# The radix digit taken from PSUM in one operation, and the even accumulator read back whole

### What is the reference?

```python
x = x + 0.5 * ffn(layernorm(x)); x = x + attn(layernorm(x)); x = x + 0.5 * ffn(layernorm(x))

def ffn(x):                                   # T = 2048, E = 8, cap = 256
    xn = x * rsqrt(mean(x * x) + EPS) * norm_weight
    probs = softmax(xn @ router_w.T + router_b)
    gates, idx = top_k(probs.T, cap)
    ye = gelu(xn[idx] @ fc1_w.T + fc1_b) @ fc2_w.T + fc2_b
    out = zeros.at[idx].add(ye * gates)
    gate_sums = zeros.at[idx].add(gates)
    return out / max(gate_sums, 1e-9)

def attn(x):                                  # b = 4, t = 512, c = 128
    q, v = split(x @ attn_W + attn_b)
    n = 1
    while n < t:                              # 9 steps
        prev = concat([identity * n rows, q[:, :t - n]])
        f = concat([prev, q]) @ freq_W + freq_b
        z = concat([sin(f), cos(f)]) @ out_W + out_b
        q = z / (max(abs(z)) + 1e-6)
        n *= 2
    return (q * v) @ proj_W + proj_b
```

### What does the change do?

In a radix round, ACT now makes the negated candidate itself and hands over its raw sum of signs; DVE's comparison takes in the factor and the offset. The partition of digit zero no longer counts in the matmul (`same` times `later`), so a float operation of DVE gives the next candidate straight from PSUM in the first five rounds. The matmul's result alternates between two banks. The even accumulator is read back whole, then the odd one. POOL adds no longer; DVE makes all additions, after the first feed-forward those of even batches 2 and 3 behind the first half's normalisation.

```diff
@@ -55,7 +55,7 @@
 CF = {}
 for _name, _width in (("ident", P), ("below", P), ("same", P), ("tile_of", TILES), ("slot", CAP), ("part", CT),
-                      ("half", CT), ("parity", 2), ("third", 3), ("right", 1), ("base", 2)):
+                      ("half", CT), ("parity", 2), ("third", 3), ("right", 1), ("base", 2), ("step", 7), ("later", 1)):
     CF[_name] = (sum(w for _, w in CF.values()), _width)
 CF_WIDTH = sum(w for _, w in CF.values())
...
@@ -77,6 +77,8 @@
     f[:, at["right"]] = 0.5 * np.pi
     f[:, at["third"]] = (p % NF)[:, None] == np.arange(3)[None]
     f[:, at["base"]] = (g * P)[:, None] * f[:, at["parity"]]
+    f[:, at["step"]] = g[:, None] * 2.0 ** np.array(SHIFTS)[None]
+    f[:, at["later"]] = (g > 0)[:, None]
     i = np.zeros((P, 2 * DIGITS + 1 + LOW), np.int32)
     for d, s in enumerate(SHIFTS):
         i[:, d] = g << s
...
@@ -155,7 +157,9 @@
         prob_odd = sb("prob_odd", [P, SIGN_TILES, EXPERTS], I32)
         signs = sb("signs", [P, SIGN_TILES * P], BF16)
         sign_sum = sb("sign_sum", [P, 1])
-        needed = sb("needed", [P, 1])
+        passing_more = sb("passing_more", [P, 1])
+        found = sb("found", [P, 1])
+        cand_from = sb("cand_from", [P, 1])
         cand_low = sb("cand_low", [P, LOW], I32)
         low_reached = sb("low_reached", [P, LOW, P], BF16)
         low_cnt = sb("low_cnt", [P, LOW])
...
@@ -371,14 +374,11 @@
                 sp.wait_ge(f["acc0"], acc_done(EXPERTS // 2))
-                read_back(0, 0)
-                read_back(0, 1)
+                for b in range(BATCHES):
+                    read_back(0, b)
                 sp.wait_ge(f["acc1"], acc_done(EXPERTS // 2))
-                read_back(1, 0)
-                read_back(1, 1)
-                for b in (2, 3):
-                    read_back(0, b)
+                for b in range(BATCHES):
                     read_back(1, b)
             for b in range(BATCHES):
                 tiles = slice(b * TPB, (b + 1) * TPB)
...
@@ -456,13 +456,6 @@
                     gather(f, k, e)
                 for e in range(EXPERTS):
                     scatter(f, k, e)
-                for b in (2, 3):
-                    tiles = slice(b * TPB, (b + 1) * TPB)
-                    pool.wait_ge(f[f"back0_{b}"], 16)
-                    pool.wait_ge(f[f"back1_{b}"], 16)
-                    nc.gpsimd.tensor_tensor(acc_sb[:, 1, tiles, :], acc_sb[:, 0, tiles, :], acc_sb[:, 1, tiles, :],
-                                            ALU.add).then_inc(f["summed"], 1)
         @block.scalar
...
@@ -516,12 +509,12 @@
                 act.wait_ge(f["cand_ps"], BATCHES)
                 for d in range(DIGITS):
-                    act.wait_ge(f["cand_neg"], d + 1)
-                    chain.link(nc.scalar.activation(
+                    act.wait_ge(f["cand"], d + 1)
+                    chain.link(nc.scalar.activation(cand_neg[:, :], cand[:, :].bitcast(F32), ACT.Copy,
+                                                    scale=-SIGN_SCALE))
+                    nc.scalar.activation(
                         signs[:, :], quad[:, :, :].rearrange("p a b -> p (a b)")[:, own_tiles * P:TOKENS], ACT.Sign,
-                        bias=cand_neg[:, 0:1], scale=SIGN_SCALE, accum_out=sign_sum[:, :]))
-                    nc.scalar.activation(needed[:, :], sign_sum[:, :], ACT.Copy, scale=-0.5,
-                                         bias=float(CAP - SIGN_TILES * P / 2)).then_inc(f["needed"], 1)
+                        bias=cand_neg[:, 0:1], scale=SIGN_SCALE, accum_out=sign_sum[:, :]).then_inc(f["signed"], 1)
                 act.wait_ge(f["prob_ps"], 1)
                 nc.scalar.activation(prob_t[:, :], bank[0][:, 0:P], ACT.Copy).then_inc(f["prob_t"], 1)
...
@@ -700,37 +693,43 @@
                     softmax(k, half)
-                link(nc.vector.memset(prefix[:, :], 0))
+                chain.mark(nc.vector.memset(found[:, :], 0.0))
+                nc.vector.tensor_copy(cand[:, :], ci[:, 0:1]).then_inc(f["cand"], 1)
                 dve.wait_ge(f["cand_ps"], own_tiles // TPB)
-                link(nc.vector.tensor_tensor(cand[:, :], prefix[:, :], ci[:, 0:1], ALU.bitwise_or))
                 for d in range(DIGITS):
-                    nc.vector.tensor_scalar(cand_neg[:, :], cand[:, :].bitcast(F32), -SIGN_SCALE, None, ALU.mult)\
-                        .then_inc(f["cand_neg"], 1)
-                    chain.mark(nc.vector.tensor_scalar(
+                    dve.wait_ge(f["cand"], d + 1)
+                    link(nc.vector.tensor_scalar(
                         compared[:, :], quad[:, :, :].rearrange("p a b -> p (a b)")[:, 0:own_tiles * P],
                         cand[:, :].bitcast(F32), None, ALU.is_ge, ALU.add, accum_out=passing[:, :]))
+                    link(nc.vector.tensor_scalar(passing_more[:, :], passing[:, :],
+                                                 float(SIGN_TILES * P / 2 - CAP), None, ALU.add))
+                    dve.wait_ge(f["signed"], d + 1)
+                    nc.vector.scalar_tensor_tensor(enough[:, :], sign_sum[:, :], -0.5, passing_more[:, :],
+                                                   ALU.mult, ALU.is_le).then_inc(f["enough"], 1)
                     if d:
-                        chain.mark(nc.vector.scalar_tensor_tensor(
-                            prefix[:, :], digit[:, :], ci[:, DIGITS + d - 1:DIGITS + d], prefix[:, :],
+                        link(nc.vector.scalar_tensor_tensor(
+                            found[:, :], bank[3 - 2 * (d % 2)][:, 0:1], float(2 ** SHIFTS[d - 1]),
+                            found[:, :], ALU.mult, ALU.add))
+                    if d < DIGITS - 2:
+                        link(nc.vector.tensor_tensor(cand_from[:, :], found[:, :], const("step")[:, d + 1:d + 2],
+                                                     ALU.add))
+                    dve.wait_ge(f["digit_ps"], d + 1)
+                    count = bank[1 + 2 * (d % 2)][:, 0:1]
+                    if d < DIGITS - 2:
+                        nc.vector.scalar_tensor_tensor(cand[:, :], count, float(2 ** SHIFTS[d]), cand_from[:, :],
+                                                       ALU.mult, ALU.add).then_inc(f["cand"], 1)
+                    elif d < DIGITS - 1:
+                        link(nc.vector.scalar_tensor_tensor(prefix[:, :], count, float(2 ** SHIFTS[d]), found[:, :],
+                                                            ALU.mult, ALU.add))
+                        nc.vector.tensor_tensor(cand[:, :], prefix[:, :], ci[:, d + 1:d + 2], ALU.bitwise_or)\
+                            .then_inc(f["cand"], 1)
+                    else:
+                        link(nc.vector.tensor_copy(digit[:, :], count))
+                        link(nc.vector.scalar_tensor_tensor(
+                            prefix[:, :], digit[:, :], ci[:, DIGITS + d:DIGITS + d + 1], prefix[:, :],
                             ALU.logical_shift_left, ALU.bitwise_or))
-                    chain.wait()
-                    dve.wait_ge(f["needed"], d + 1)
-                    nc.vector.tensor_scalar(enough[:, :], passing[:, :], needed[:, :], None, ALU.is_ge)\
-                        .then_inc(f["enough"], 1)
-                    last = d == DIGITS - 1
-                    if not last:
-                        link(nc.vector.tensor_tensor(cand[:, :], prefix[:, :], ci[:, d + 1:d + 2], ALU.bitwise_or))
-                    dve.wait_ge(f["digit_ps"], d + 1)
-                    link(nc.vector.tensor_scalar(digit[:, :], bank[1][:, 0:1], -1.0, 0.0, ALU.add, ALU.max))
-                    shift = ci[:, DIGITS + d:DIGITS + d + 1]
-                    found = prefix if last else cand
-                    link(nc.vector.scalar_tensor_tensor(found[:, :], digit[:, :], shift, found[:, :],
-                                                        ALU.logical_shift_left, ALU.bitwise_or))
                 link(nc.vector.tensor_tensor(cand_low[:, :], prefix[:, 0:1].to_broadcast([P, LOW]),
                                              ci[:, 2 * DIGITS + 1:2 * DIGITS + 1 + LOW], ALU.bitwise_or))
...
@@ -837,20 +836,17 @@
                         chain.mark(ins)
                 return ins
-            def residual_ahead(k):
-                for b in range(2):
+            def residual_ahead(k, batches):
+                for b in batches:
                     dve.wait_ge(ffn[k][f"back0_{b}"], 16)
                     chain.mark(add_gated(b, 0))
             def residual(k, b):
                 f = ffn[k]
-                if b < 2:
-                    dve.wait_ge(f[f"back1_{b}"], 16)
-                    chain.wait()
-                else:
-                    dve.wait_ge(f["summed"], b - 1)
+                dve.wait_ge(f[f"back1_{b}"], 16)
+                chain.wait()
                 add_gated(b, 1).then_inc(f["res"], 1)
                 dve.wait_ge(f["res"], b + 1)
...
@@ -864,17 +860,19 @@
                 ffn_norm(0, half)
             dve.wait_ge(s_const, 16 * 5)
```

(15 more changed lines are left out.)

### Where does the old version spend its time?

The page is one execution under the profiler, slowest core; times in us unless marked ns, Lnnn a source line. Parts: engine busy times, 40 slices in busy tenths (PEclk is TensorE's granted clock), DMA queues, the critical chain, the costliest instruction groups (busy, mean ns, idle before and its releaser), DMA issues.

```text
span 353.4 us, 5471 instructions
## 1 busy us (share of the span) xinstructions
PE 223.0 (63%) x1760; PEld 171.1 (48%) x1760; DVE 215.8 (61%) x786; ACT 164.0 (46%) x367; POOL 93.9 (27%) x91
## 2 busy tenths in 40 slices
PE   0970033999400779999999999986820218999000
PEld 0860032899300336666666666665720116998000
DVE  5747774233228918888888888899457681233053
ACT  2644402534200587887778887833555132433000
POOL 2245006778842000000000000000000027778802
PEclk9999999999955699999999999996555555999655
DMA  6999201223455000000000000000220002223484
GB/s 189 360 317 394 98 1 41 55 56 37 35 102 161 1 2 0 2 2 2 2 0 2 2 2 0 2 3 0 64 63 0 1 14 59 55 42 34 57 213 131
DMA packets 25767, 22.97 MB, mean 65 GB/s; under 512 B 3088, under 2 KB 23312, under 8 KB 25232
## 3 DMA queue, kind: packets, MB, share of 16 engines
q1 hardware_dynamic: 20432, 14.14, 12.9%
q0 software_dynamic: 5312, 8.52, 11.2%
HBM read 13.09 MB, written 9.57 MB: 64 GB/s over the span
## 4 chain that ended last, share of the span: by engine, by line
PE 41%; DVE 21%; POOL 14%; issue 10%; ACT 7%; DMA 6%; SPq 0%; DVEq 0%; POOLq 0%
POOL acc L446 9%; PE quad L1090 6%; PE bank L1146 5%; PE quad L1129 5%; PE pair L1129 5%; POOL taken L434 4%; ACT signs L520 4%; PE quad L1093 4%; PE pair L972 3%; PE quad L1042 3%; DVE stats L625 2%; DMA acc<-y_gated,token_i 2%; DVE xres L834 2%; DMA acc_sb<-acc 2%; PE bank L962 2%
## 5 line engine op out<-in xcount | busy, mean ns | idle before, releaser
L434 POOL DMA_INDIRECT taken<-rows,token_i x32 | 30.6, 955 | 205.7 <-DVE token_i L794 196.6
L446 POOL DMA_INDIRECT acc<-y_gated,token_i x32 | 45.3, 1415 | 9.8 <-issue 9.4
L544 ACT ACTIVATE hidden<-quad,weights 128x256 f32<-128x256 f32 x64 | 26.9, 471 | 41.7 <-PE quad L1042 41.3
L962 PE MATMUL bank<-cf,normed 128*128 128x128 f32 x48 | 11.0, 400 | 39.0 <-DVE normed L656 38.9
L1042 PE MATMUL quad<-taken_t,weights 128*128 128x256 f32 x128 | 34.2, 415 | 1.8 <-DVE taken_t L805 1.8
L1056 PEld LDWEIGHTS pair<-weights,hidden 128*128 128x128 f32 x256 | 30.8, 192 | 0.7
L1056 PE MATMUL pair<-weights,hidden 128*128 128x128 f32 x256 | 30.8, 275 | 0.0
L834 DVE SCALAR_TENSOR_TENSOR xres<-acc_sb,gate_sum,xres 128x128 f32<-128x128 f32 x48 | 14.5, 368 | 26.2 <-DMA acc_sb<-acc 23.2
L813 DVE TENSOR_TENSOR y_sum<-pair,fc_bias 128x256 f32<-128x256 f32 x16 | 6.8, 425 | 37.4 <-PE pair L1056 37.4
L475 ACT ACTIVATE normed<-xres,shift_by,newton 128x128 f32<-128x128 f32 x24 | 9.9, 483 | 40.2 <-DVE shift_by L649 40.2
L1042 PEld LDWEIGHTS quad<-taken_t,weights 128*128 128x128 f32 x128 | 25.3, 209 | 6.5 <-DVE taken_t L805 3.2
(11 more groups left out here) (153 smaller groups left out, 475.2 us busy)
## 6 DMA issues: line engine op xcount, KB each, us to landing
weights<-in_blob SPq DMA_DIRECT2D x8, 514.0 KB, 8.6
acc<-acc_sb POOLq DMA_DIRECT2D x4, 1024.0 KB, 8.1
acc_sb<-acc SPq DMA_DIRECT2D x16, 256.0 KB, 4.0
rows<-normed SPq DMA_DIRECT2D x4, 544.0 KB, 3.9
xres<-in_x SPq DMA_DIRECT2D x4, 256.0 KB, 3.4
out<-xres SPq DMA_DIRECT2D x4, 256.0 KB, 3.3
fc_bias<-in_fc_b SPq DMA_DIRECT2D x1, 512.0 KB, 5.9
taken<-rows,token_i POOLq DMA_INDIRECT x32, 2.5
```

The lines of the kernel that those rows point to most:

```text
L434: nc.gpsimd.indirect_dma_start(out=taken[:, e, c, :], out_offset=None, in_=rows_dram[k], in_offset=bass.IndirectOffsetOnAxis(ap=token_i[:, ...
L446: nc.gpsimd.indirect_dma_start(out=acc_dram[k][e % 2], out_offset=bass.IndirectOffsetOnAxis(ap=token_i[:, n:n + 1], axis=0), in_=y_gated[: ...
L544: ins = nc.scalar.activation(hidden[:, e % 2, ft, :], quad[:, 2 * (e % 2) + half, t * CAP:(t + 1) * CAP], ACT.Gelu, bias=weights[:, e, FF ...
L962: ins = nc.tensor.transpose(bank[b % 2][:, t * P:(t + 1) * P], normed[:, b * TPB + t, 0:C], ident)
```

### How long did it take before?

| what | value |
|---|---|
| time, median of 3 runs | 355.98 us (355.45 to 356.03) |
| profiled execution: its own time | 355.18 us |
| profiled execution: its span | 353.4 us |
| PE busy | 223.0 us (63%) |
| DVE busy | 215.8 us (61%) |
| ACT busy | 164.0 us (46%) |
| POOL busy | 93.9 us (27%) |
| read-backs `acc_sb<-acc`, 256 KB each, x16 | 4.0 us from issue to landing (median) |
| stores `out<-xres`, 256 KB each, x4 | 3.3 us from issue to landing (median) |
| chain that ended last | PE 41%, DVE 21%, POOL 14%, issue 10%, ACT 7%, DMA 6% |

### Did it help?

Run time went down by 1.5%.

The kernel now takes 350.39 us (median of 4 runs, 349.70 to 351.23) where the one before takes 356.00. The ratio is 0.9847, with a 95% interval of 0.9826 to 0.9869: 5.5 us less by the ratio. The profiled execution took 351.23 us by its own time, the slowest of the four, with a span of 349.4 us; the one before took 355.18 with a span of 353.4. The two traces are therefore 4.0 us apart, less than the medians.

A forecast was written before the change was run, and what follows sets the result against it. Serial chains in three stages, not engines' total work, were taken to set the pace: 355.98 - 3.8 (radix rounds) - 4.1 (end) + 1.2 (before attention) = 349.3 us, range 347.0 to 352.0 us.

The forecast's parts named there:

- ring of the radix search: Radix search: a serial chain of small steps through ACT, PE and DVE, not an engine's total work, sets the pace.
- The radix rounds: Both feed-forward layers: dropping `needed` and `digit` saves 2.0 us each, 4.0 us, or 3.8 us in the sum.
- The 0.2 us set aside for the two added additions: Radix rounds: the two added additions just fit beside PE's round trip, which may cost 0.2 us.
- The end of the kernel: After the last scatter: additions end earlier, last store follows as before, 4.6 us less; scatter delayed 0.5 us, so 4.1 us.
- Between the first feed-forward and attention: Between layer one and attention: DVE's chain costs 0.8 us net, the scatter's delay another 0.4 us; 1.2 us lost.
- 1.5 us given back by POOL: Between layer one and attention: without POOL's additions, DVE's small operations get back 1.5 us.
- 2.3 us for eight more additions of DVE: Before attention: eight additions of batches 2 and 3 enter DVE's chain ahead of the second half, costing 2.3 us.
- 0.4 us for a later scatter: Between layer one and attention: the scatter's delay costs another 0.4 us.
- the way to a slower kernel: Attention: PE's start moves against its granted clock, which stays low longer, over 7 us, about 357 us; slower: chance 0.02.

### Why the direction and the size came out nearly as forecast, and where two terms missed

The forecast was 349.3 us, and 350.39 were measured, inside its range of 347.0 to 352.0 and 5.6 us under the kernel before where 6.7 had been forecast. That the sum is so near is in part luck. The gain of the radix rounds was put too low and the loss ahead of attention far too low, and these two errors work against each other. The gain at the end came near its forecast only with 1.3 us that the forecast did not have.

The main cause of the faster time is the shorter ring of the radix search. With its rounds alone changed, the kernel took 350.29 us; the one before, measured beside it, took 354.88, ratio 0.987. The rest of the change gives about 4 us at the end of the kernel and takes about 3 us between the first feed-forward and attention. With that middle place put back as it was, the kernel took 346.32 us beside the same 354.88, ratio 0.9752.

**The radix rounds: 3.8 us forecast, 4.6 measured** (2.3 and 2.6 us in the two layers of the traces). The forecast took one operation of ACT and one of DVE out of each round. The mechanism was right: ACT's `needed` and DVE's `digit` left the ring, and ACT's own negation costs about what DVE's did. A round went from 2.75 to 2.25 us where nothing disturbed it, 0.50 us where 0.37 was counted. What was not counted is that two operations that stayed became shorter: the step to the next candidate takes 0.16 us where the shift with OR took 0.22, and the comparison `enough` 0.16 where it took 0.22. The old forms read a scalar operand from a column in SBUF (the shift, ACT's `needed`), the new ones have a constant there. The one such shift that is left, in the last round, still takes 0.22 us. That this is the reason wasn't tried by itself; in `enough` the kind of operation changed too, and in the step to the next candidate the number type. The 0.2 us set aside for the two added additions was hardly needed. They end before PE's count arrives, but for one round of layer one, in which one of them took 0.50 us beside an operation of POOL and the round took 2.54 us.

**The end of the kernel: 4.1 us forecast, 3.2 in the traces and 4.2 by the ratios.** From the last scatter's issue to the end it took 19.2 us before and 16.1 after. That only odd reads stand behind the scatter, and that DVE then adds without waiting for POOL, came as forecast. Two sizes were off. The scatter was delayed by 2.0 us (3.91 to 5.92 us to land) where 0.5 was forecast. And DVE's sixteen additions, one after the other, take 4.67 us from the first odd batch on, so that they and not the last read set the end; the forecast left them 0.8 us less. The last addition ends 13.35 us after the scatter's issue instead of 15.18, 1.8 us gained and not 4.1. What made up for it is that the end of the span comes 2.7 us after the last addition instead of 4.05, which the forecast had unchanged. The 1.3 us are in SP's last wait, behind the last store: it waits for PE's queue for 0.2 us instead of 1.5. This goes with the end of the kernel in all six traces: 1.5 us in the two that read back and add there as before, 0.2 us in the four with the new order. What PE's queue does in that time is not shown.

The reads beside it are what delays the scatter: with all reads put behind it, it landed in 3.38 us. Both use the same DMA engines, which were busy for 0.99 or more of each microsecond from 334 to 338 us; that the engines are what they contend for is the likely reason, and was not tried apart. The Trainium skill (page "DMA: Bandwidth & Descriptors", section "Queues, rings and completion order") says that each engine takes its queues in turn, a packet at a time. The runs agree as far as they go: the scatter's time to land grows with the reads beside it. The turns by packet are not to be seen in them.

**Between the first feed-forward and attention: a loss of 1.2 us forecast, 4.1 us in the traces and about 3.3 by the ratios.** This is the step that failed. The forecast added up 1.5 us given back by POOL, 2.3 us for eight more additions of DVE, and 0.4 us for a later scatter. Two parts of it held. The end of POOL's additions gave DVE back 1.5 us: two small operations of 0.70 and 1.12 us now take 0.17. The Trainium skill (page "SBUF — State Buffer", section "SBUF: two separate sides") says that POOL and certain operations of DVE, those with two inputs in SBUF among them, lock one another out of a shared pair of ports for a whole instruction. The trace agrees for the one of 1.12 us, which has two inputs: it ended when POOL's addition of 1.27 us did. The one of 0.70 us has one tensor input, and ended with POOL's addition too. The other part that held is the eight additions ahead of the second half, which cost 2.3 us in its chain (twelve in 3.42 us where four took 1.14). The scatter's delay came to 1.5 us (the first odd addition starts 8.29 us after the last scatter's issue instead of 6.80) where 0.4 was forecast, since all four even reads, 1 MB, now run beside it; with no read beside it the scatter landed in 3.33 us, with two in 3.8 to 4.1, with four in 5.1 to 5.9.

The other part of the miss was kept out of the sum and named only as the way to a slower kernel: PE's clock. The first half now reaches PE 2.3 us sooner and the second no sooner than before, so that PE stands still for 3.3 us between them. The lines below are from the timeline after: `shift_by`, the transposes of the second half behind an idle time of 3.30 us, and a scan step's matmuls, which take 1.12 us.

```profile
123.29 0.17 DVE L642 SCALAR_TENSOR_TENSOR shift_by<-mv,newton 128x8 f32<-128x8 f32 x1
...
124.51 1.40 PE L960 MATMUL bank<-cf,normed 128*128 128x128 f32 x8 [3.30 <-DVE normed L649]
...
125.84 1.12 PE L1088 MATMUL quad<-q,freq_sb 128*64 128x256 f32 x4
```

Before, the idle time was 0.89 us and the same matmuls took 0.65 us:

```profile
124.31 1.40 PE L962 MATMUL bank<-cf,normed 128*128 128x128 f32 x8 [0.89 <-DVE normed L656]
125.64 0.65 PE L1090 MATMUL quad<-q,freq_sb 128*64 128x256 f32 x4
```

The granted clock, at full speed (2.4 GHz) in the stretch from 120 to 124 us, was 0.74 of it from 124 to 128 and 0.84 from 128 to 132, that is, part of the time at the lower level (1.2 GHz): it was 0.50 in each microsecond from 126 to 129. Between `shift_by` of the second half and the second layer's probabilities the kernel lost 1.6 us more: that `shift_by` came 0.21 us later than before, those probabilities 1.84 us later. That stretch took 133.0 us in all four traces without the fall, the one before among them, and 134.6 to 134.7 in the two with it. The clock's 1.6 us, the scatter's 1.5, the eight additions' 2.3 and some 0.2 us of short pauses between them, less the 1.5 that POOL gave back, are the 4.1. The runs tie the fall to the gap: with the additions moved in front of the odd read-back, PE's idle time shrank to 1.83 us, the clock stayed at full speed, and the kernel took 346.49 us; with the gap kept and all reads behind the scatter the fall was there again (PE idle for 3.58 us). The Trainium skill (page "TensorE: Matmul & The Clock Gate", section "Part 1: The HAM clock gate") has half speed as the default state and recent activity as what lifts it; the trace agrees, with the numbers just given.

What stays open: the three runs of the changed kernel that were not traced were up to 1.5 us faster than the traced one, and whether their clock fell as deep is not known. Their mean granted clock over the whole run was 0.851 to 0.856, against 0.846 in the traced one, so the fall may have been absent there, and the ratios may hold less of it than the trace does.

### What carries over to other kernels?

Work that is taken off one engine and put on another has to be placed in the waits of the new one: here moving eight additions out of the stretch between two halves and into a wait for the read-back was worth 2.5 us by the ratios (0.9847 to 0.9775). When two halves feed PE, bringing the first forward without the second opens a gap, and a fall of the clock (1.6 us here) can come on top, as it did in the traced execution. Reads that are started early share the DMA engines with the last write that they are meant to overlap, so count the delay of that write, by the bytes put beside it, into the sum.

### What did the runs show of the hardware?

- A last indirect scatter with addition took 3.3 to 3.4 us to land with nothing beside it, 3.8 to 4.1 us with 0.5 MB of reads and 5.1 to 5.9 us with 1 MB.
- A gap of PE of 3.3 to 3.6 us soon after the clock had risen came with a second fall; gaps of 0.75 to 1.83 us at the same place did not.
- SP's last wait of the kernel, for PE's queue behind the last store, took 1.5 us in two kernels and 0.2 us in four that differ from them in the order of the last read-backs and additions; why is not shown.
- On one column of 128 partitions an undisturbed operation of DVE with a constant as its scalar took 0.15 to 0.16 us, from PSUM too, and the two forms with a scalar from SBUF took 0.22; type and kind of operation differ as well.
- Two additions of POOL (1.26 us each) stretched a DVE operation of 0.17 us to 0.70 and another to 1.12, each to the end of the addition.
